# The key stage of a decoder layer in another order: statistics in batches, keys times input, output weight folded into the key-value blocks

## The diff under test

Statistics are taken for 8 or 16 tiles at a time, without a loop register and with one drain for each pass. All eight input tiles are normalised at once (`xn_all`) and turned at once (`xT_all`); the loop keeps keys, key scores and context. The value product leaves the loop: features are multiplied with the normalised input, and that small result with `wv`. The key-value block of a pair of heads is multiplied with the output weight (`wo`), so that attention's own product and its copy go from every turn. The second batch's blocks are made between the steps of tile 0's chain, saved to memory, and loaded into `wo` after tile 3's attention output. `turn_of(-1)` is written out in another order. The ring of expert rows starts after the save.

```diff
 # sync: order of loads
+sp.dma_start(x_all, x_rows).then_inc(ld_x_all, 16)
+sp.dma_start(wT[:, 0], split(a["WkT"])).then_inc(ld_kT, 16)
+sp.dma_start(wk, split(a["Wk"])).then_inc(ld_wk, 16)
+sp.dma_start(ctx_all[:], ctx_rows).then_inc(ld_ctx, 16)
+sp.dma_start(wT[:, 1], split(a["WqT"])).then_inc(ld_qT, 16)
...
+sp.wait_ge(ks_sb, B)
+sp.dma_start(ksum_later, qT_swap[0:1, :]).then_inc(ksum_saved, 16)
+sp.wait_ge(kvo_sb, 4)
+sp.dma_start(kvo_later, kvo_save).then_inc(kvo_saved, 16)
...
+sp.wait_ge(ao_ps, TPB)
+sp.dma_start(wo[:].rearrange("p c d -> p (c d)"), kvo_later).then_inc(kvo_in, 16)
 # vector: statistics
-with dve.Fori(0, count) as t:
-    link(dve.bn_stats(stats[:], src[:, t, :]))
-    link(dve.bn_aggr(mvd[:], stats[:]))
-    link(dve.tensor_copy(mv[:, t + first, :], mvd[:]))
+for t in range(count):
+    dve.bn_stats(stats_all[:, t, :], src[:, t, :])
+dve.drain()
+for t in range(count):
+    dve.bn_aggr(mv[:, t + first, :], stats_all[:, t, :])
...
 # tensor: the loop over tiles
-turn(3, xn[:], 3 * DC).then_inc(turned, 1)
...
-rows_by(2, xnT[:], wv, INNER).then_inc(v_ps, 1)
+tile_rows(0, t, wk).then_inc(k_ps, 1)
+pe.wait_ge(c_ready, t + 1)
+for c in range(DC):
+    for i in range(2):
+        ins = pe.transpose(ps[:, 2, (2 * c + i) * P:(2 * c + i + 1) * P],
+                           xn[:, i * D + c * P:i * D + (c + 1) * P], ident[:])
...
+tile_rows(1, t, gk).then_inc(gk_ps, 1)
...
+def keys_by_input(b, c):
+    pe.wait_ge(kf_ready, (b + 1) * TPB)
+    if b:
+        pe.wait_ge(kvo_sb, 2)
+    for n in range(0, INNER, 512):
+        ins = product(ps[:, c, n:n + 512], [(xn_all[:, b * TPB + i, c * P:(c + 1) * P],
+                                             kf[:, b * TPB + i, n:n + 512]) for i in range(TPB)])
+    ins.then_inc(keys_ps, 1)
+
+def key_values(b):
...
+    for p in range(PAIRS):
+        span = slice(p * P, (p + 1) * P)
+        ins = product(ps[:, 2, span], [(wv[:, c, span], turned_keys[:, c, span]) for c in range(DC)])
+    ins.then_inc(kv_ps, 1)
+
+def key_values_out(b):
+    pe.wait_ge(kv_sb, 2 * b + 2)
+    for p in range(PAIRS):
+        slot = (0, 2 if b else 1)[p // 4]
+        ins = pe.matmul(ps[:, slot, (p % 4) * D:(p % 4 + 1) * D], blk[:, p, :], wo_raw[:, p, :],
+                        start=True, stop=True)
...
+tile_rows(3, 0, wq).then_inc(q_ps, 1)
+pe.wait_ge(q_sq, 1)
+tile_rows(3, 0, gq).then_inc(gq_ps, 1)
+key_sums(0, 2)
...
+keys_by_input(0, 0)
+keys_by_input(0, 1)
...
+key_values(0)
...
-def attention(t):
...
 def attention_out(t, half):
-            pe.wait_ge(attn_sb, t + 1)
-        ins = deep_half(pre_b, wo, half)
+            pe.wait_ge(qfT_sb, t + 1)
+            if t < TPB:
+                pe.wait_ge(kvo_sb, 2)
+            else:
+                pe.wait_ge(kvo_in, 16)
+        ins = deep_half(pre_a, wo, half)
...
-for t in range(-1, TILES + 2):
+key_values_out(0)
+turn_features(0)
+attention_out(0, 0)
+attention_out(0, 1)
+keys_by_input(1, 0)
+turn_out1(0)
+pe.wait_ge(ld_d, 16 * 11)
+hidden(0, 0)
+hidden(0, 1)
+keys_by_input(1, 1)
+hidden_out(0, 0)
+hidden_out(0, 1)
+key_values(1)
+pe.wait_ge(keys_sb, 4)
+key_sums(1, 1)
+key_values_out(1)
+turn_query_input(0)
+cross_queries(0, 0)
+cross_queries(0, 1)
...
+for t in range(TILES + 2):
     turn_of(t)
```

More of the change, by code:

```diff
@@ L151, in decoder_layer @@
         rdn_cols = ps[:, 2, 0:512]
-        ld_in, ld_prep, ld_vec, ld_a, ld_d, ld_late, ld_x = (
-            sem(n) for n in ("ld_in", "ld_prep", "ld_vec", "ld_a", "ld_d", "ld_late", "ld_x"))
+        ld_x_all, ld_ctx, ld_kT, ld_qT, ld_proj, ld_vec, ld_wk, ld_wq, ld_wv, ld_kvx, ld_wo, ld_d, ld_x = (
+            sem(n) for n in ("ld_x_all", "ld_ctx", "ld_kT", "ld_qT", "ld_proj", "ld_vec", "ld_wk", "ld_wq", "ld_wv",
+                             "ld_kvx", "ld_wo", "ld_d", "ld_x"))
         consts_zero, consts = sem("consts_zero"), sem("consts")
         g_ps, g_ready = sem("g_ps"), sem("g_ready")
-        prep, turned, turned_sb = sem("prep"), sem("turned"), sem("turned_sb")
-        k_ps, gk_ps, v_ps, c_ps = sem("k_ps"), sem("gk_ps"), sem("v_ps"), sem("c_ps")
-        k_sq, kd_ready, v_sb, c_sb = sem("k_sq"), sem("kd_ready"), sem("v_sb"), sem("c_sb")
+        x_ready, xT_ps, xT_sb = sem("x_ready"), sem("xT_ps"), sem("xT_sb")
+        c_ready, cT_ps, cT_sb = sem("c_ready"), sem("cT_ps"), sem("cT_sb")
+        k_ps, gk_ps, c_ps = sem("k_ps"), sem("gk_ps"), sem("c_ps")
+        k_sq, kd_ready, c_sb = sem("k_sq"), sem("kd_ready"), sem("c_sb")
         kmax_own, kmax_all, gmax_neg = sem("kmax_own"), sem("kmax_all"), sem("gmax_neg")
-        kf_exp, kf_ready, kv_ps, kv_sb = sem("kf_exp"), sem("kf_ready"), sem("kv_ps"), sem("kv_sb")
+        kf_exp, kf_ready, ks_ps, ks_sb = sem("kf_exp"), sem("kf_ready"), sem("ks_ps"), sem("ks_sb")
+        keys_ps, keys_sb, kv_ps, kv_sb, kvo_ps, kvo_sb = (
+            sem(n) for n in ("keys_ps", "keys_sb", "kv_ps", "kv_sb", "kvo_ps", "kvo_sb"))
+        kvo_saved, kvo_in = sem("kvo_saved"), sem("kvo_in")
         xn_d, xnT_ps, xnT_sb = sem("xn_d"), sem("xnT_ps"), sem("xnT_sb")
@@ L197, in _ @@
         def _(sp):
[L199 to L208, removed]
+            sp.dma_start(x_all, x_rows).then_inc(ld_x_all, 16)
[3 more added lines that the diff above has]
+            sp.dma_start(wT[:, 1], split(a["WqT"])).then_inc(ld_qT, 16)
+            sp.dma_start(wkvx[:, :, 0:DH], split(a["Wkvx"])[:, :, 0:DH]).then_inc(ld_kvx, 16)
+            sp.dma_start(wkvx[:, :, DH:3 * DH], split(a["Wkvx"])).then_inc(ld_kvx, 16)
+            sp.dma_start(wq[:], split(a["Wq"])).then_inc(ld_wq, 16)
+            sp.dma_start(wv, split(a["Wv"])).then_inc(ld_wv, 16)
+            for dst, name in ((wqx, "Wqx"), (wqe, "Wqe")):
                 sp.dma_start(dst[:], split(a[name])).then_inc(ld_d, 16)
@@ L214, in _ @@
                              allow_slow_non_contiguous=True).then_inc(ld_d, 16)
[L215 to L224, removed]
+            sp.dma_start(wff2, split(a["Wff2"])).then_inc(ld_d, 16)
+            sp.wait_ge(g_ps, 2)
+            sp.dma_start(wff1, split(a["Wff1"])).then_inc(ld_d, 16)
+            sp.wait_ge(gk_ps, TILES)
+            sp.dma_start(wo_raw, split(a["Wo"])).then_inc(ld_wo, 16)
+            sp.wait_ge(c_ready, TILES)
+            for dst, name in ((w2, "W2"), (wox, "Wox")):
+                sp.dma_start(dst, split(a[name])).then_inc(ld_d, 16)
+            sp.wait_ge(kd_ready, TILES)
+            sp.dma_start(w1[:], split(a["W1"])).then_inc(ld_d, 16)
+            sp.wait_ge(cT_ps, TILES)
             sp.sem_inc(ksum_ok, 1)
@@ L256, in _ @@
             pool.memset(ident[:], 0.0).then_inc(consts_zero, 1)
-            pool.memset(projblk, 0.0).then_inc(consts_zero, 1)
+            pool.memset(blk[:], 0.0).then_inc(consts_zero, 1)
             pool.memset(keyblk[:], 0.0).then_inc(consts_zero, 1)
             pool.wait_ge(consts_zero, 3)
+            for i in range(2):
+                pool.dma_start(projblk[i * DH:(i + 1) * DH, i * DH:(i + 1) * DH], a["projT"]).then_inc(ld_proj, 16)
             pool.affine_select(out=ident[:], in_=ident[:], compare_op=ALU.not_equal, fill=1.0, base=0,
                                pattern=[[-1, P]], channel_multiplier=1).then_inc(consts, 1)
-            for i in range(2):
-                pool.dma_start(projblk[i * DH:(i + 1) * DH, i * DH:(i + 1) * DH], a["projT"]).then_inc(ld_vec, 16)
             pool.dma_start(vecs[:], a["vecs"].rearrange("v d -> (v d)").partition_broadcast(P)
@@ L296, in _ @@
         def _(act):
-            for slot_free in (k_sq, v_sb, c_sb, sc_sb):
-                act.sem_inc(slot_free, FREE)
+            act.sem_inc(sc_sb, FREE)
             act.wait_ge(g_ps, 1)
@@ L303, in _ @@
             ins.then_inc(g_ready, 1)
+            act.wait_ge(xT_ps, 1)
+            for i in range(2):
+                act.activation(Tf[:, (6 + i) * INNER:(7 + i) * INNER], ps[:, 2 + i, :], ACT.Copy).then_inc(xT_sb, 1)
             act.wait_ge(g_ps, 2)
             for c in range(DC):
-                ins = act.activation(gq[:, c, :], ps[:, 2 + c, :], ACT.Copy, scale=DN)
+                ins = act.activation(gq[:, c, :], ps[:, c, :], ACT.Copy, scale=DN)
             ins.then_inc(g_ready, 1)
-            with act.Fori(0, TILES) as t:
-                act.wait_ge(turned, t + 1)
-                act.activation(xnT[:], ps[:, 3, 0:3 * D], ACT.Copy).then_inc(turned_sb, 1)
+            for t in range(TILES):
@@ L313, in _ @@
                 act.wait_ge(k_ps, t + 1)
[L314 removed]
+                if t:
+                    act.wait_ge(kd_ready, t)
                 act.activation(k_squares, ps[:, 0, :], ACT.Square).then_inc(k_sq, 1)
[L316 to L317 removed]
+                act.wait_ge(cT_ps, t + 1)
+                if t:
+                    act.wait_ge(c_ps, t)
+                act.activation(xnT[:, 0:2 * D], ps[:, 2, 0:2 * D], ACT.Copy).then_inc(cT_sb, 1)
@@ L323, in _, with key_exp, turned_keys_copy @@
                                ACT.Copy).then_inc(c_sb, 1)
-            act.wait_ge(gmax_neg, 1)
-            with act.Fori(0, TILES) as t:
```

(236 more changed lines are left out.)

66 lines of the change are left out of this document (33 added, 33 removed).

## The computation

```python
q = jnp.einsum('bnd,dhk->bnhk', x, Wq)
k = jnp.einsum('bnd,dhk->bnhk', x, Wk)
v = jnp.einsum('bnd,dhk->bnhk', x, Wv)
qf = _softmax_kernel_feats(q, proj, True)    # ratio * (exp(q.proj - |q|^2/2 - max over features) + eps)
kf = _softmax_kernel_feats(k, proj, False)   # the same, with one max over all keys
kv = jnp.einsum('bnhm,bnhd->bhmd', kf, v)
num = jnp.einsum('bnhm,bhmd->bnhd', qf, kv)
den = jnp.einsum('bnhm,bhm->bnh', qf, jnp.sum(kf, axis=1))
attn = num / den[..., None]
attn_out = jnp.einsum('bnhd,hdo->bno', attn, Wo)
out1 = _layernorm(x + attn_out, ln1_g, ln1_b)
...
cn = layer_norm(context, cln_g, cln_b)       # cross attention: keys and values come from cn
kv = cn @ Wkv
```

## Where the time went without the edit

| | |
|---|---|
| time, median of 3 (lowest to highest) | 1583.91 us (1581.73 to 1584.44) |
| profiled execution: time, span | 1583.95 us, 1582.1 us |
| busy TensorE, VectorE, ScalarE, GpSimd | 1264.9, 983.7, 735.1, 641.3 us |
| mean granted TensorE clock | 0.921 of full |
| first score matmul of tile 0 | 316.39 us from the start of the span |

### Its profile

How to read it: one execution, slowest core, us unless ns; L and a number is a source line. 1 busy time by engine, 2 the same in 40 slices (tenths; PEclk the granted TensorE clock), 3 DMA queues, 4 the chain that set the end, 5 groups by cost and what they waited for, 6 DMA issues and landing times.

```text
span 1582.1 us, 23967 instructions
## 1 busy us (share of the span) xinstructions
PE 1264.9 (80%) x7952; PEld 927.6 (59%) x7952; DVE 983.7 (62%) x3983; ACT 735.1 (46%) x1390; POOL 641.3 (41%) x658
## 2 busy tenths in 40 slices
PE   2598865579878899999999999999999988754454
PEld 2244543446746767776786777677677755543343
DVE  3444312334477779769877976986797686475332
ACT  1122301034334557647755764775586566522222
POOL 1000000000002557546555754664565466476774
PEclk9699887889989999999999999999999999887777
DMA  8000220000001556546555654555565455465664
GB/s 315 1 0 0 80 83 0 17 1 1 16 2 47 158 147 200 150 131 177 158 159 155 187 149 141 170 160 147 161 182 150 138 170 165 135 181 158 190 199 142
DMA packets 67999, 194.77 MB, mean 123 GB/s; under 512 B 12241, under 2 KB 23857, under 8 KB 67506
## 3 DMA queue, kind: packets, MB, share of 16 engines
q0 software_dynamic: 51536, 169.06, 36.9%
q1 hardware_dynamic: 15074, 20.13, 3.7%
q10 hardware_dynamic: 1280, 4.20, 1.1%
HBM read 188.10 MB, written 1.05 MB: 120 GB/s over the span
## 4 chain that ended last, share of the span: by engine, by line
PE 47%; DVE 23%; issue 8%; POOL 7%; ACT 7%; DMA 6%; DVEq 2%; ACTq 0%; SPq 0%; POOLq 0%
PE ps L995 17%; PE ps L1240 8%; POOL region L289 7%; PE ps L1024 6%; PE ps L1199 5%; DMA region<-in_table,experts 4%; DVE nmx L802 4%; DVE region L660 4%; PE ps L1221 3%; PE ps L1018 3%; ACT T L455 2%; DVEq L550 1%; DVE T L844 1%; DVE topi L852 1%; PE ps L1265 1%
## 5 line engine op out<-in xcount | busy, mean ns | idle before, releaser
L289 POOL DMA_INDIRECT region<-in_table,experts x640 | 635.6, 993 | 749.8 <-issue 517.1
L1240 PE MATMUL ps<-region 128*128 128x256 f32 x1280 | 329.9, 411 | 98.6 <-ACT region L424 98.6
L1240 PEld LDWEIGHTS ps<-region 128*128 128x128 f32 x1280 | 256.3, 206 | 181.1 <-ACT region L424 106.8
L660 DVE CUSTOM_DVE_ANT_0 region<-region,xc 128x256 f32<-128x256 f32 x640 | 239.6, 421 | 113.5 <-DMA region<-in_table,experts 110.1
L802 DVE TENSOR_REDUCE nmx<-ps 128x1 f32<-128x1024 f32 x128 | 156.4, 1222 | 114.4 <-PE ps L1199 111.5
L424 ACT ACTIVATE region<-ident,hdot 128x128 f32<-128x128 f32 x640 | 197.7, 389 | 21.2 <-DVE hdot L670 21.2
L461 ACT ACTIVATE T<-ps 128x1024 f32<-128x1024 f32 x128 | 130.3, 1018 | 148.6 <-PE ps L1024 148.6
L1024 PE MATMUL ps<-ident,T 128*128 128x128 f32 x1088 | 151.4, 285 | 45.2 <-ACT T L455 37.1
L1024 PEld LDWEIGHTS ps<-ident,T 128*128 128x128 f32 x1088 | 122.3, 145 | 104.3 <-ACT T L455 56.0
L455 ACT ACTIVATE T<-ps,nmx 128x1024 f32<-128x1024 f32 x128 | 142.5, 1113 | 72.2 <-DVE nmx L802 71.3
L1199 PE MATMUL ps<-kT,T 64*128 64x512 f32 x256 | 150.4, 669 | 30.5 <-ACT T L455 20.6
(11 more groups left out here) (187 smaller groups left out, 1680.8 us busy)
## 6 DMA issues: line engine op xcount, KB each, us to landing
region<-in_table,experts POOLq DMA_INDIRECT x640, 3.6
qT_swap<-T ACTq DMA_DIRECT2D x16, 256.0 KB, 3.4
w2ox<-in_ctx SPq DMA_DIRECT2D x1, 2048.0 KB, 11.6
region<-in_Wff SPq DMA_DIRECT2D x1, 2048.0 KB, 7.5
vecs<-in_vecs POOLq DMA_DIRECT2D x1, 1152.0 KB, 8.7
T<-in_x SPq DMA_DIRECT2D x1, 1024.0 KB, 6.2
region<-in_WkT SPq DMA_DIRECT2D x1, 1024.0 KB, 13.5
region<-in_WqT SPq DMA_DIRECT2D x1, 1024.0 KB, 11.1
```

The costliest lines, as they stand in the source:

```text
L289: pool.indirect_dma_start(rows[:, slot, :], None, a["table"], bass.IndirectOffsetOnAxis(experts[:, g * TOPK + i:g * TOPK + i + 1], 0)).the ...
L660: ins = dve.tensor_tensor_reduce(rows[:, slot, 0:D], rows[:, slot, 0:D], xc[:], 1.0, 0.0, ALU.mult, ALU.add, hdot[:, j:j + 1])
L1240: pe.matmul(expert_sum, rows[:, slot, 0:P], rows[:, slot, D:2 * D], start=False, stop=(j == NE - 1), skip_group_check=True).then_inc(rows_ ...
```

## Forecast, written ahead of the run

The prediction took the prologue as bound by a chain of hand-offs between TensorE, ScalarE and VectorE, with no engine full, and TensorE as busy 112.55 of 120 us in the turns. 1583.9 - 84 - 8 = 1492 us, range 1468 to 1516.

## Timing with the edit

The edit saved 6.4% of the run time.

The changed kernel takes 1482.82 us, the median of 4 runs (1478.58 to 1487.26), against 1584.18 us for the kernel before: a ratio of 0.9363, 95% interval 0.9328 to 0.9399. The profiled execution took 1478.58 us, its span is 1476.6 us and its mean granted TensorE clock (as a share of the full clock) 0.947. The four runs took 1478.58, 1479.53, 1486.12 and 1487.26 us, and the profiled one is the fastest of them, so differences of a few microseconds are read from the traces and not from the medians.

A forecast was written before the change was run, and what follows sets the result against it.

The forecast's parts named there:

- 84 us saved in the prologue: Up to the first score matmul: 69 us less in start and key loop, 25 less behind it, about 10 us overfilled.
- 8 us in the loop over turns: Loop over tiles: the 1.89 us attention product and its copy go in seven turns; 8 of possible 13 us taken.
- a chain in which no engine is full: Up to the first score matmul at 316.39 us: TensorE, ScalarE and VectorE hand one tile to each other.
- 9.4 us a tile: Key loop: 7.0 us for two products plus 2.4 us context, VectorE hidden; ends near 115 us, about 69 us less.
- the input needs no new load: Loop end to attention output: 52 us counted, as queries and features run beside the exponentials; 25 us less.
- overfill the gaps of tile 0's chain: Attention output to scores, 55 us in the old kernel: the second batch's products add about 10 us.
- The way to a slower kernel: Low clock and second batch's products swallow the prologue's gain, folded weight's reload stalls the loop: about 1590 us; slower 0.02.

## Review

### Why the prediction was right, and where it was not

The main cause of the measured outcome is the key loop: 15.7 us a tile became 9.06 us, and the loop gave 53.2 of the 99.0 us saved ahead of the first score matmul. Put back into the changed kernel, the third product alone gave 12.50 us a tile, the turning of the input with its waits alone 12.49 us, and both together 15.64 us, the old pitch within 0.1 us; with both, the kernel took 1526.16 us (one execution) instead of 1482.82. So half of the loop's gain is TensorE work that left it (3.44 us a tile), and half is the hand-off that left it (3.43 us): two short pauses and two transposes a tile, 2.3 us, and 1.1 us of lower clock behind the pauses.

The second cause is the start. The loop starts 25.8 us earlier, and most of that is worth its length only because VectorE's statistics are done sooner: with the old statistics put back the first key product still came at 32.35 us, but TensorE then stood still for 16.4 us until the first context tiles were normalised, the first score came 22.8 us later and the kernel took 1500.13 us.

The third part is the stretch from the loop's end to tile 0's attention output, 20.9 us shorter. No run took it apart. By the rows, the old kernel finished 30.15 us of key-value products, then loaded the input, and made queries and features only behind that; the changed kernel has the queries and feature scores done by 116.2 us, before the load lands, and 26.1 us of products for the first batch ahead of the fold (22.28 and 3.82).

The forecast was 1492 us, from 84 us saved in the prologue and 8 us in the loop over turns; in the profiled executions 99.0 and 6.5 us were saved. Point by point:

- The prologue was called a chain in which no engine is full. For the key loop this does not hold: TensorE was busy 113.7 of the 125.9 us, and that is why taking work from it counts as much there as ending the hand-offs.
- The key loop was said to become 9.4 us a tile with VectorE's part hidden behind TensorE, from a start near 36 us to an end near 115, and this mechanism held. The start was 32.7 us, the pitch 9.06, the end 105.4: 79 us gained where 69 were counted. The term was too small by 10 us: 3 us of it from the start and 6 from the loop, which had been given a slow beginning and longer tiles than TensorE, once it never paused (granted clock 0.98), needed.
- From the end of the loop to the attention output 25 us were counted, because "the input needs no new load". That step failed. Tile 0's input is loaded again, behind four loads of 1 MB on the same queue; it landed after 8.51 us, and VectorE stood still until 119.87 us although the feature scores, which it needs next, had come by 116.2. With the normalised input copied from where it already lay, so that nothing waited for this load, the key sums came 5.2 us sooner after the loop's start. The stretch gained 20.9 us.
- The second batch's products were said to overfill the gaps of tile 0's chain by about 10 us. That step failed too: the stretch is 55.9 us with them and was 55.0 us without them in the old kernel; with 17 us of these products left out of the changed kernel it was 55.5 us. The sum had added them to a chain timed at the old clock (0.81). With them in the gaps the granted clock there is 1.00, without them 0.84, and with them the chain's own matmuls are shorter: the hidden layer's first product 3.81 us instead of 6.46, its output product 3.45 instead of 5.88.
- In the turns, 8 of 13 us were counted for the attention product that goes. From first to last score matmul the old kernel takes 1047.7 us (316.4 to 1364.1), the changed one 1041.1 (217.4 to 1258.5), and the six runs made from it 1037.7 to 1040.3: 7 to 10 us. That the rest is lost to waits for other engines was only argued; no run took the product alone back.
- The way to a slower kernel, a stall at the reload of the folded weight, did not come: the reload was issued at 536.9 us and landed 4.7 us later, and the first matmul that reads it starts at 666.7 us. About 218 us follow the last score matmul in both kernels.

The load that was counted as gone made the forecast of the prologue 4 us too large, the products in the gaps made it 9 us too small and the loop's term 10 us too small: 84 - 4 + 9 + 10 gives the 99 us. The time stayed inside the range, 1468 to 1516 us, on the side of its lower end. That it lay no further off is in part luck, since the failed steps point in opposite directions.

### What to carry to other kernels

Where one tile is handed around between engines, count a pause of TensorE twice: its length, and the clock that it takes from the matmuls behind it (here 2.3 us a tile of pauses and transposes, and 1.1 us of clock). Work whose order is free is cheap in such pauses: here 17 us of another batch's products cost 0.4 to 2 us. Before a sum counts a load as gone, look for the wait on its semaphore in the new order of instructions, and for what stands ahead of it on its queue.

### What the runs showed of the hardware

- With two pauses of 0.73 and 0.96 us in each tile of some 12 us, the granted clock of the loop was 0.90; without them it was 0.98, also with a third product in the loop. The same 16 matmul rows took 8.83 us in two tiles of three and 7.13 us in the third.
- Statistics of a 128x256 tile cost VectorE 1.47 us as three instructions, each followed by a drain instruction, in a loop over a register, and 0.42 us in a batch of eight (2.71 us for the first instructions and 0.64 us for the second, divided by 8), while the first of these instructions is busy for 0.43 us in the one and 0.34 us in the other.
- A load of 128 KB took 8.51 us behind 4 MB of other loads on its queue; the median of the eight loads of this form in the same execution is 3.7 us.
